# Two-layer gated cross-attention network: second layer's slots without a loop, output projections with GpSimd adding the gated bias, placement ahead of the splits

**Profiler page.** One profiled execution on the slowest core, in us unless ns is written; L12 is line 12 of the kernel. 1 busy time (PEld: TensorE's weight loads), 2 busy tenths in 40 slices (PEclk: granted clock), 3 DMA queues, 4 the chain that ended last, 5 costly groups with the idle time before them and its releaser, 6 DMA issues. The chain is left out here.

```text
span 1734.9 us, 23795 instructions
## 1 busy us (share of the span) xinstructions
PE 1489.8 (86%) x7833; PEld 870.2 (50%) x7834; DVE 1148.8 (66%) x2268; ACT 859.8 (50%) x1543; POOL 243.6 (14%) x384
## 2 busy tenths in 40 slices
PE   5668888779998899994699999999999999687883
PEld 3333333268886788883353333433433334654552
DVE  4738989564112677765599999999999981631334
ACT  3214767623222565551227777777777777321110
POOL 2000000000200334431100000000000000064641
PEclk9787999978998999997659999999999999688996
DMA  8944111030103899992622212111121100525115
GB/s 286 355 149 131 54 45 55 17 123 6 46 1 117 315 341 339 333 335 82 183 76 76 47 25 48 25 25 25 28 45 25 24 2 1 123 87 157 39 42 166
DMA packets 108142, 190.84 MB, mean 110 GB/s; under 512 B 10798, under 2 KB 80419, under 8 KB 108039
## 3 DMA queue, kind: packets, MB, share of 16 engines
q1 hardware_dynamic: 98145, 159.38, 28.9%
q0 software_dynamic: 7584, 27.93, 4.4%
q10 hardware_dynamic: 2310, 2.23, 0.4%
HBM read 145.20 MB, written 43.79 MB: 109 GB/s over the span
## 5 line engine op out<-in xcount | busy, mean ns | idle before, releaser
L1143 DVE TENSOR_REDUCE attend_piece_max<-attend_p_bank 128x1 f32<-128x400 f32 (+3 forms) x1280 | 668.9, 588 | 68.0 <-PE attend_p_bank L1025 55.1
L1123 ACT ACTIVATE attend_probs<-attend_s_bank 128x512 f32<-128x512 f32 (+1 forms) x1053 | 549.5, 605 | 230.3 <-PE attend_s_bank L1039 230.0
L1025 PE MATMUL attend_p_bank<-keep_a_k_st,keep_a_q_st 62*128 62x400 f32 (+1 forms) x1024 | 319.8, 422 | 14.0 <-DMA keep_a_q_st<-q_rows 9.8
L1039 PE MATMUL attend_s_bank<-keep_a_q_st,keep_a_k_st 64*128 64x512 f32 x806 | 297.0, 444 | 20.3 <-ACT attend_probs L1123 4.4
L1039 PEld LDWEIGHTS attend_s_bank<-keep_a_q_st,keep_a_k_st 64*128 64x128 f32 x806 | 126.3, 182 | 252.7 <-ACT attend_probs L1123 249.9
L1056 PE MATMUL attend_o_bank<-attend_probs,keep_a_v_st 128*32 128x512 f32 (+1 forms) x1664 | 222.5, 607 | 1.3 <-ACT attend_probs L1123 1.2
L1025 PEld LDWEIGHTS attend_p_bank<-keep_a_k_st,keep_a_q_st 62*128 62x128 f32 x1024 | 165.6, 194 | 51.6 <-DVE attend_piece_max L1143 30.4
L1883 DVE TENSOR_TENSOR slots_w_low<-slots_w_up,slots_w_high 128x2048 fp32r<-128x2048 f32 x44 | 100.6, 2287 | 42.6 <-ACT slots_w_high L1879 42.6
L1025 PE MATMUL attend_p_bank<-attend_k_st,attend_q_st 62*128 62x512 f32 x256 | 96.9, 490 | 18.2 <-DMA attend_k_st<-ones_rows 17.7
L1653 DVE TENSOR_TENSOR share_hid<-share_b_bank,share_g_act 128x512 f32<-128x512 f32 (+1 forms) x40 | 27.5, 690 | 125.8 <-PE share_b_bank L1463 104.7
L1039 PE MATMUL attend_s_bank<-attend_q_st,attend_k_st 64*128 64x512 f32 x247 | 93.9, 460 | 18.2 <-DMA attend_q_st<-q_rows 10.5
(11 more groups left out here) (280 smaller groups left out, 2048.4 us busy)
## 6 DMA issues: line engine op xcount, KB each, us to landing
slots_w_up<-in_L_ffn_W_dram SPq DMA_DIRECT2D x44, 1024.0 KB, 8.3
slots_w_dn<-in_L_ffn_W_dram SPq DMA_DIRECT2D x23, 1024.0 KB, 5.7
prep_raw<-in_mask_BxSxS_ik_dram POOLq DMA_DIRECT2D x16, 800.5 KB, 8.2
sorted<-keep_zeros SPq DMA_DIRECT2D x6, 1088.0 KB, 7.9
k_rows<-prep_k_part SPq DMA_DIRECT2D x8, 800.5 KB, 6.2
keep_a_k_st<-k_rows SPq DMA_DIRECT2D x32, 200.1 KB, 3.5
collect_back<-back SPq DMA_DIRECT2D x9, 512.0 KB, 7.9
q_rows<-prep_q_part SPq DMA_DIRECT2D x8, 512.0 KB, 7.5
```

The costliest lines, as they stand in the source:

```text
L1025: last = pe.matmul(bank[:, 0:even(kn)], q_st[rows, slot, t * P:(t + 1) * P].bitcast(F32R), k_st[rows, slot, k0:k0 + even(kn)].bitcast(F32R ...
L1039: last = pe.matmul(out, k_st[rows, hs, kt * P:kt * P + kn].bitcast(F32R), q_st[rows, hs, q0:q0 + CH].bitcast(F32R), start=True, stop=not m ...
L1123: act.activation(probs[0:kn, (kt + hs) % RING, q0:q0 + CH], score_bank(i, h, hs, kt, c)[0:kn, :], ACT.Exp).then_inc(exp_done, 1)
L1143: dve.tensor_reduce(dst, bank_of(i, n)[:, 0:kn], AX.X, ALU.max).then_inc(entry_done, 1)
```

**Starting point.**

| | us |
|---|---|
| before, median of 3 runs | 1735.21 (1734.17 to 1737.07) |
| profiled execution, its own time | 1736.63 |
| its span in the profile | 1734.9 |
| TensorE busy | 1489.8 (86%) |
| VectorE busy | 1148.8 (66%) |
| ScalarE busy | 859.8 (50%) |
| GpSimd busy | 243.6 (14%) |
| granted TensorE clock, mean | 0.918 |

**Reference program.**

```python
# x: (1, 2048, 256); context: (1, 1601, 256); 16 heads of 16; two layers l = 0, 1
x = x + tanh(g_xattn[l]) * xattn_l(layernorm(x), ctx, ...)      # layer 0 masked, layer 1 not
x = x + tanh(g_ffn[l])   * ffn_l(layernorm(x), ...)

def xattn(...):
    ...
    return concat_heads(softmax(q @ k.T / 4) @ v) @ wo + bo     # the output projection

# layer 1's ffn: 8 experts of width 192, two for each token, and a shared expert
logits = x @ W_gate_router
scores = sigmoid(logits)
_, sel = top_k(scores + expert_bias, 2)
w = scores[sel] / (scores[sel].sum(-1) + 1e-20)
shared = silu(x @ Wg_s) * (x @ Wu_s) @ Wd_s
routed = silu(xr @ Wg[e]) * (xr @ Wu[e]) @ Wd[e]                # xr: the rows of expert e
out = shared + w[:, 0] * routed_0 + w[:, 1] * routed_1
```

**Modification.** Three things. The second layer's slots are written out in full on TensorE, ScalarE and VectorE. In both output projections VectorE does two operations a tile instead of three: GpSimd computes gate times bias once and adds it to x ahead (in the first layer within the projection, in the second during attention's iterations 1 to 9), VectorE adds gate times product to that, and takes each tile's statistics one tile later. In the second layer's routing, the places are computed ahead of the splits of weights and x. "Lost" rows of the first layer (those without a key) are now marked in the gate.

```diff
--- before.py
+++ after.py
@@ -781,7 +781,7 @@
             "values": sc.sb("values", [P, KT, D], F32), "v_st": sc.sb("v_st", [P, RING, KT, VW], F32)}
 
 
-def attend(nc, const, scratch, l, keys, attn, row_max, mask=None, key_mask=None, stacks=None):
+def attend(nc, const, scratch, l, keys, attn, row_max, mask=None, key_mask=None, stacks=None, x_now=None):
 
     masked, row_masked = mask is not None, key_mask is not None
     S, KT, LATE, PIECES, NP, keys_of = keys.S, keys.KT, keys.late, keys.pieces, len(keys.pieces), keys.keys_of
@@ -813,6 +813,8 @@
         tail_zero = sc.sem("tail_zero")
         k_zero, q_zero = sc.sem("k_zero"), sc.sem("q_zero")
         fixed = sc.sem("fixed")
+        offset = sc.sb("offset", [P, D], F32) if x_now is not None else None
+        scaled, based = sc.sem("scaled"), sc.sem("based")
         v_ready = sc.sem("v_ready")
         entry_ready = sc.sem("entry_ready")
         entry_done = sc.sem("entry_done")
@@ -997,6 +999,13 @@
                     if not isinstance(i, int) or i >= RING:
                         wait(pool, pv_done, (i - 2) * KT, apart=True)
                     pool.tensor_copy(v_st[:, slot, :, 0:DK], values[:, :, bass.ds(i * DK, DK)]).then_inc(v_ready, 1)
+                if x_now is not None and i == 1:
+                    pool.tensor_scalar(offset[:, :], const["bo"][:, l], const["gates"][:, l:l + 1], None, ALU.mult)\
+                        .then_inc(scaled, 1)
+                    pool.wait_ge(scaled, 1)
+                if x_now is not None and 2 <= i < 2 + QT // 2:
+                    for t in (2 * i - 4, 2 * i - 3):
+                        pool.tensor_tensor(x_now[:, t], x_now[:, t], offset[:, :], ALU.add).then_inc(based, 1)
 
             iterations(pool, body)
 
@@ -1214,14 +1223,15 @@
         sc = Scope(nc, ctx, f"out{l}")
         x_in = x_now if x_src is None else sc.sb("x_in", [P, QT, D], F32)
         a_t = sc.sb("a_t", [P, DB, T], F32)
-        biased = sc.sb("biased", [P, 2, D], F32)
-        lost = sc.sb("lost", [P, 3, QT], F32)
+        offset = sc.sb("offset", [P, D], F32)
+        lost, gate = sc.sb("lost", [P, 3, QT], F32), sc.sb("gate", [P, QT], F32)
         t_bank = [sc.ps(f"t_bank{n}", [P, CH], F32) for n in range(4)]
         y_bank = [sc.ps(f"y_bank{n}", [P, D], F32) for n in range(4)]
         landed = [sc.sem(f"landed{n}") for n in range(4)]
         marked, turned = sc.sem("marked"), sc.sem("turned")
         copied = sc.sem("copied")
-        ready, with_bias, added, counted = sc.sem("ready"), sc.sem("with_bias"), sc.sem("added"), sc.sem("counted")
+        ready, added, counted = sc.sem("ready"), sc.sem("added"), sc.sem("counted")
+        scaled, based = sc.sem("scaled"), sc.sem("based")
         block = ctx.enter_context(nc.Block())
         last_head = (H - 1) % RING
 
@@ -1250,7 +1260,7 @@
                 pe.wait_ge(copied, n + 1)
                 for t in (2 * n, 2 * n + 1):
                     if t >= 4:
-                        pe.wait_ge(with_bias, t - 3)
+                        pe.wait_ge(added, t - 3)
                     for b in range(DB):
                         last = pe.matmul(y_bank[t % 4][:, :], a_t[:, b, t * P:(t + 1) * P], const["wo_t"][:, l, b],
                                          start=(b == 0), stop=(b == DB - 1))
@@ -1273,20 +1283,31 @@
                 dve.tensor_scalar(lost[:, 1], lost[:, 0], 3.0e38, None, ALU.mult).then_inc(marked, 1)
                 dve.wait_ge(marked, 2)
                 dve.tensor_tensor(lost[:, 2], lost[:, 1], lost[:, 1], ALU.subtract).then_inc(marked, 1)
-            else:
-                dve.memset(lost[:, 2], 0.0).then_inc(marked, 3)
-            dve.wait_ge(marked, 3)
-            for t in range(QT):
-                dve.wait_ge(ready, t + 1)
-                if x_src is not None and t % 4 == 0:
-                    dve.wait_ge(landed[t // 4], 16)
-                dve.scalar_tensor_tensor(out=biased[:, t % 2], in0=y_bank[t % 4][:, :], scalar=lost[:, 2, t:t + 1],
-                                         in1=const["bo"][:, l], op0=ALU.add, op1=ALU.add).then_inc(with_bias, 1)
-                dve.wait_ge(with_bias, t + 1)
-                dve.scalar_tensor_tensor(out=x_now[:, t], in0=biased[:, t % 2], scalar=const["gates"][:, l:l + 1],
-                                         in1=x_in[:, t], op0=ALU.mult, op1=ALU.add).then_inc(added, 1)
-                dve.wait_ge(added, t + 1)
-                dve.bn_stats(stats[:, t], x_now[:, t]).then_inc(counted, 1)
+                dve.wait_ge(marked, 3)
+                dve.tensor_scalar(gate[:, :], lost[:, 2], const["gates"][:, l:l + 1], None, ALU.add).then_inc(marked, 1)
+                dve.wait_ge(marked, 4)
+            for t in range(QT + 1):
+                if t < QT:
+                    dve.wait_ge(ready, t + 1)
+                    if l == 0:
+                        dve.wait_ge(based, t + 1)
+                    dve.scalar_tensor_tensor(out=x_now[:, t], in0=y_bank[t % 4][:, :],
+                                             scalar=gate[:, t:t + 1] if l == 0 else const["gates"][:, l:l + 1],
+                                             in1=x_in[:, t], op0=ALU.mult, op1=ALU.add).then_inc(added, 1)
+                if t:
+                    dve.wait_ge(added, t)
+                    dve.bn_stats(stats[:, t - 1], x_now[:, t - 1]).then_inc(counted, 1)
+
+        if l == 0:
+            @block.gpsimd
+            def _(pool):
+                pool.tensor_scalar(offset[:, :], const["bo"][:, l], const["gates"][:, l:l + 1], None, ALU.mult)\
+                    .then_inc(scaled, 1)
+                pool.wait_ge(scaled, 1)
+                for t in range(QT):
+                    if t % 4 == 0:
+                        pool.wait_ge(landed[t // 4], 16)
+                    pool.tensor_tensor(x_in[:, t], x_in[:, t], offset[:, :], ALU.add).then_inc(based, 1)
 
 
 class Moe:
@@ -1586,9 +1607,6 @@
                                               in1=biased[:, :, :], op0=ALU.mult, op1=ALU.add))
                 first_best(biased[:, :, :], 1)
                 dve.tensor_tensor(chosen[:, :, :], picked[:, 0], picked[:, 1], ALU.add).then_inc(chosen_ready, 1)
-                for n in range(2):
-                    split_w(n)
-                    split_x(n)
 
             def weigh():
                 for k in range(K):
@@ -1640,6 +1658,9 @@
 
             if l == 1:
                 place_tokens()
+                for n in range(2):
+                    split_w(n)
+                    split_x(n)
                 weigh()
             for c in range(NC):
                 for f in range(FT):
@@ -1997,12 +2018,7 @@
 
         def steps(eng, body):
 
-            for s in range(3):
-                body(s, s % 2)
-            with eng.Fori(3, NS - 3, 2) as j:
-                for u in range(2):
-                    body(j + u, (3 + u) % 2)
-            for s in range(NS - 2, NS + 2):
+            for s in range(NS + 2):
                 body(s, s % 2)
 
         def is_slot(s):
@@ -2273,7 +2289,7 @@
                 if l == 0:
                     attend_masked(nc, io, const, scratch, everything, attn, row_max, window)
                 else:
-                    attend(nc, const, scratch, l, unmasked, attn, row_max, stacks=stacks)
+                    attend(nc, const, scratch, l, unmasked, attn, row_max, stacks=stacks, x_now=x_now)
                 project_out(nc, const, l, attn, row_max, io["x"][0] if l == 0 else None, x_now, stats)
             with ExitStack() as part:
                 keep = Scope(nc, part, f"keep_f{l}")
```

**Effect.** The kernel now needs 1.6% less time.

The changed kernel takes 1707.36 us (median, 1705.17 to 1712.57) beside 1735.84 us for the kernel before in the same comparison: ratio 0.9841, 95% interval 0.9826 to 0.9857, so about 28 us (1.6%) faster. The forecast was 1707 us within 1700 to 1717.

A forecast was written before the change was run, and what follows sets the result against it. The prediction took TensorE to set the pace in the second layer's slots and VectorE to be last in the output projections. It summed 15 + 1 + 5 + 6 + 1 = 28 us, all serial, to 1707 us, range 1700 to 1717.

The forecast's parts named there:

- 15 us for the steps: Second layer's slots: 30 steps averaging 3.23 us would all run at about 2.73 written out, 15 us less.
- 1 us for the loop's first return: Second layer's slots: the 6.3 us before 1597.30 also hold the first loop return beside a wait for rows; 1 us counted.
- Second layer's projection, forecast 5 us: Second layer's output projection: with two operations a tile VectorE ends about 1 us behind TensorE, near 1484, 5 us less.
- First layer's projection, forecast 6 us: First layer's output projection: 6 us less, as GpSimd must first add to x, about 0.7 us for the first tile.
- Routing, forecast 1 us gained: Second layer's routing: scatters 1.6 us earlier, splits 10 us later, mostly absorbed in TensorE's idle time; 1 us gained.
- The strongest case against: Second layer's slots: all 33 written-out steps wait for instructions, 3.75 instead of 3.23 us, +17 us, about 1741 us; slower 0.03.

The follow-up runs named there:

- the repeated run: The changed kernel run and profiled once more with no edit: 1707.2 us, ratio 0.9824 to the kernel before.

**Why the prediction was right.**

The main cause of the measured gain is that the second layer's 39 slots no longer run in a hardware loop. With the loop put back alone the kernel took 1727.31 us instead of 1707.36, and the slots 123.7 us instead of 102.7, what they took before: 21.0 us of the 29.5 that the two traces differ by. In thirty of the steps alone, none of which holds the long wait for rows from DRAM, the loop cost 19.2 us.

**Slots, forecast 15 us for the steps and 1 us for the loop's first return, measured 21.0.** The mechanism was right: at each return TensorE stood still without a wait that the profile shows, 10.2 us in all over 15 turns before, 0.0 us after. A loop of four steps a turn gave back about half (113.8 us). The size was too small because I priced a written-out step at 2.73 us, the time of a step inside a turn. That step was itself in the loop: written out it takes 2.594 us. On TensorE the surplus lies at one place of each step, the group of up matmuls: it starts 0.88 us late across a return and 0.19 us late inside a turn, and takes 1.55 us instead of 1.46; the other matmuls keep their pace. The trace before already held the right price, in the last two products, which come from steps behind the loop:

```profile
1699.59 0.36 DVE L2157 TENSOR_TENSOR slots_hid<-slots_u_bank,slots_g_act 128x192 f32<-128x192 f32 x1 [1.21 <-ACT slots_g_act L2143]
1702.18 0.36 DVE L2157 TENSOR_TENSOR slots_hid<-slots_u_bank,slots_g_act 128x192 f32<-128x192 f32 x1 [1.23 <-ACT slots_g_act L2143]
```

They are 2.59 us apart. The thirty steps that the forecast counted took 96.8 us before and 78.2 after, 18.6 us less. The rest is at the ends, above all in the first five steps (18.8 us before, 16.7 after from the first to the sixth product). The 1 us for the first return did not come in this pair of traces: that step also waits for the rows from DRAM, and it took 6.3 us before and 6.6 after. But in the four other profiled runs with the slots written out it took 2.6 to 2.9 us, and the slots 100.6 to 101.4, so the gain over the trace before is 21.0 to 23.1 us. What makes the rows late in one execution and not in another was not isolated.

**Second layer's projection, forecast 5 us, measured 4.9.** VectorE was last because of three operations a tile. With two it needs 0.86 us a tile, TensorE 1.08, and it ends 1.2 us behind TensorE. In the repeated run the block is 6.3 us shorter.

**First layer's projection, forecast 6 us, measured 5.8.** GpSimd's adds of 0.72 us a tile delay only the start. With both projections as before and everything else changed, the kernel took 1714.91 us, and the two blocks 10.8 us more, which agrees with 5.8 + 4.9. GpSimd's adds during the second layer's attention cost nothing that shows: from the first to the last copy of a head's outputs it is 525.0 us without them and 524.9 to 525.1 with them.

**Routing, forecast 1 us gained, measured 3.6 us lost in the trace after.** This step of the prediction, that the scatters would end earlier by most of what the placement starts earlier, failed in size and sign. Placement does start 1.8 us sooner (1.6 forecast). But the splits, each a VectorE operation with two operands from SBUF, lengthen the scatters beside them, which the forecast put at nothing. From the first to the last scatter it is 43.4 to 43.5 us in all five profiled runs with placement ahead, 41.7, 41.7 and 42.4 us in the three with the splits first. So 1.0 to 1.8 us go back. Two of the four splits that were moved, and two scatters beside them, in the timeline after:

```profile
1513.46 1.32 POOL L1427 DMA_INDIRECT sorted<-keep_x_x_n,keep_f_place  x1 [0.31 <-issue]
1513.87 1.22 DVE L1580 TENSOR_TENSOR share_x_low<-keep_x_x_nt,share_x_high 128x1024 fp32r<-128x1024 f32 x1
1515.08 1.30 POOL L1427 DMA_INDIRECT sorted<-keep_x_x_n,keep_f_place  x1 [0.30 <-issue]
1515.47 1.22 DVE L1580 TENSOR_TENSOR share_x_low<-keep_x_x_nt,share_x_high 128x1024 fp32r<-128x1024 f32 x1
```

With the splits first the same two scatters took 1.05 and 0.96 us before. The first four scatter steps are 0.7 to 0.8 us longer in this way. The rest of the loss comes from two later subtractions, which run beside scatters in either order: they lengthened theirs to 1.42 and 1.86 us before, and after one of them lengthened its scatter to 2.00 us and the other a copy of GpSimd's between two scatters from 0.20 to 1.57 us. How much such a subtraction costs depends on the moment at which it meets the scatter. The one with 2.00 us, and an undisturbed scatter behind:

```profile
1534.62 1.21 DVE L1580 TENSOR_TENSOR share_x_low<-keep_x_x_nt,share_x_high 128x1024 fp32r<-128x1024 f32 x1
1534.66 2.00 POOL L1427 DMA_INDIRECT sorted<-keep_x_x_n,keep_f_place  x1 [0.30 <-issue]
1536.97 0.96 POOL L1427 DMA_INDIRECT sorted<-keep_x_x_n,keep_f_place  x1 [0.30 <-issue]
```

The scatter takes 2.00 us instead of 0.96: 1.04 us more, most of the subtraction's 1.21. The Trainium skill, "GPSIMD Engine Reference", Specifications, says that GpSimd shares its SBUF interfaces with VectorE and contends with it where VectorE reads two inputs from SBUF. This trace agrees, with 2.00 us against 0.96; that it is these interfaces, and nothing else of the subtraction, no run here separates.

Another 2.8 us of the routing's 3.6 lie ahead of the placement, in code that no edit touched. From the last normalized tile to the router's scores TensorE is busy all the time, and the stretch took 15.3 us at a granted clock of 0.50 in the trace after, 12.6 us at 0.58 when the same kernel was profiled again, and 9.4 and 15.3 us in two profiles of the kernel with only the splits put first, which is the same code up to there. My first reading was that the shorter projection costs the clock because TensorE now stands still for 3.9 us instead of 8.0 before that stage. The repeats refute that every kernel has its own value; a tendency they leave open. With the shorter projections the six profiled runs took 15.3 us four times (two of them the runs with a loop put back), 12.6 once and 9.4 once; with the projections as before both took 12.6. The Trainium skill, "TensorE: Matmul & The Clock Gate", Part 1, says that the point at which the clock changes depends on where the work falls in a window that runs freely, and so varies, by about 500 ns either way. The repeats agree that it varies, with 15.3 and 12.6 us for one kernel, but by more than that figure; what in this stage's work keeps the clock low for so long is not shown.

The last 0.8 us come at the end: from the instruction that fetches the first slots' rows from DRAM to the first copy of such rows it is 3.1 us after and 2.3 before. It was 2.6 to 3.2 us in all six profiled runs with the shorter projections and 2.2 and 2.3 in the two without; no run isolates why.

**The sum.** The forecast of 28 us and the measured 28 us agree closer than their terms do, and that is luck: the slots gave 5 us more than I counted, the routing of that execution 4.6 us less. In the repeated run of the changed kernel the routing lost only 0.7 us, and the stretch from the first layer's first collected tile to the second layer's last copy of attention took 3.6 us more than before, nearly all of it ahead of the first of GpSimd's adds, so the total moves by a few us between executions whatever the terms.

**The strongest case against** was that written-out steps would each wait for their instructions as the return did. It did not happen: 31 steps in a row have the same 2.594 us, with no "issue" time ahead of their first matmul.

**Open.** Why a step inside the loop is 0.1 to 0.2 us longer even away from the return was not isolated. Writing out also removes addresses and waits taken from registers, but no run separates these. Whether placement first is worth a few tenths of a us either way is below what these runs resolve.

**What to carry to other kernels.**

Where one engine sets the pace in a short hardware loop, look at its "issue" idle time ahead of the first instruction of a turn: here 16 returns and the steps between them cost about 21 us, and a loop of four steps a turn saved about half of that. Price a written-out step from steps that are outside the loop, not from the better step inside it. Moving a VectorE operation that reads two SBUF operands beside a chain of GpSimd scatters that ends the block can give back all that the earlier start brings. Before an unexpected loss in one trace is explained by the edit, profile the same kernel again.

**What the runs showed of the hardware.**

- A return of the loop of two steps costs the pipeline that TensorE bounds about 1.15 us: a step of about 3.75 us against 2.594 written out, in each of some 15 turns.
- Away from a return too, a step in the loop took longer, 2.73 us against 2.594. On TensorE this shows at the group of up matmuls, which starts 1.05 us behind the start of the down matmuls instead of 0.86 and takes 1.55 us instead of 1.46.
- An indirect DMA instruction on GpSimd that starts with a VectorE subtraction of two SBUF operands (1.21 us) takes 2.00 us instead of 0.96 in the trace after; a copy of GpSimd's beside another such subtraction takes 1.57 us instead of 0.20.
- With TensorE busy in both, the same router stage of the same kernel took 15.3 and 12.6 us, at granted clocks of 0.50 and 0.58: a difference of a few us between two traces in such a stage is no evidence on an edit.
